# A fused adapter and attention block on one core: start of the first chunk, end of stage A, and the jobs of the first and last units placed anew

## The chip, the core and the metric

One core of a Trainium2 chip runs the whole program. The time is that of the device, in microseconds, from launch to end. TensorE (PE) multiplies, VectorE (DVE), ScalarE (ACT) and GpSimd (POOL) work on tiles of 128 partitions, SyncE (SP) issues nearly all DMA transfers. Each engine runs its own instructions in order and waits on semaphores for the others.

## The reference

x has 2 sequences of 1024 rows of 512 numbers. The adapters (LoRA) of 8 groups of 256 rows each are picked by `gate`.

```python
x = x + 0.5 * ffn(layernorm(x))      # layernorm(x) @ kernel + bias + own and shared low-rank terms
x = x + attention(layernorm(x))      # q, k, v, causal softmax with 32 heads of 16, output projection
x = x + 0.5 * ffn(layernorm(x))      # the same weights again

# the low-rank terms of group b
Ax = A_eff[b] @ x.T;  delta = B_eff[b] @ Ax      # A_eff, B_eff: gate-weighted sums over 16 adapters, rank 32
Ax_s = A_shared @ x.T;  delta += B_shared @ Ax_s
```

## The kernel before

Float32 precision is kept by splitting each operand into a high part, which ScalarE rounds ("hi"), and a low part, which VectorE makes as the difference ("lo" or "cut"). A product is three matmuls: hi by lo, lo by hi, hi by hi (`project`, L94).

The program has three stages, each a block of its own; between two blocks all engines meet.

**Stage A** goes over 4 chunks of 512 rows (4 tiles of 128): layernorm, first FFN (`ffn_base`, the low-rank `down` L104 and `up` L136), second layernorm, then the projections to v, q and k, stored to DRAM. `turn(i, n)` is the transposition of tile n by TensorE, followed by `turn_hi` on ScalarE and `turn_lo` on VectorE. In the first chunk the weights are split too, and the adapters are gated: `b_factors` and `a_factors` on TensorE, whose results ScalarE copies (`up_taken`, `down_taken`) and splits (`factor_a`, `factor_b`). `weights(2)` splits the V weights. The gated b factors go to DRAM and back (`b_scr`, `load_own_b`) before `factor_b` can split them.

**Stage B** goes over 16 units of 4 heads of one sequence. A unit is 20 rounds (k = 0 to 19) of two products K by Q, whose results ScalarE turns into exponentials (L1420); products with V (`values`, L1598) stand behind some rounds. Beside them TensorE computes, for the *next* unit, the scores from which VectorE takes the row maxima: 18 jobs (`RING`), each with its result in one of two places in PSUM (`place_of`: even and odd jobs), freed by VectorE's take (L1132, L1125, L1120). A *join* (L1141 to L1151, four short operations, 0.9 us) makes -max of one half of the rows (c = 0 or 1) from the takes so far. `neg_rows` on SyncE stores it, waits for that store, and loads it into two rows of the q pack of that unit; the first round of a unit waits for half 0, a later one for half 1. `BESIDE` says which job stands beside which round, `JOIN_AT` behind which job each join comes. For unit 0 the jobs (`FIRST`, same jobs, numbers 0 to 17) run in stage A, in the q and k products of the last chunk: behind product j (`FIRST_BEHIND`) or between its 12 matmuls (`FIRST_AMID`, by the number of matmuls done).

SyncE's order in a unit is: `neg_rows` of half 1, 13 loads of the packs of the unit after the next, stores of the last results, `neg_rows` of half 0 of the next unit, a store. All are in one DMA queue. Near the end, the sums of the exponentials of sequence 0 are inverted, stored and loaded again over 16 rows each (`load_reciprocals`, 8 DMAs of 128 KB): in the unit with two left (`left == WEIGHTS_LEFT`, unit 13 of 0 to 15). The last unit computes the output side of chunk 0 in between.

**Stage C** projects the attention results of the other 3 chunks and runs the second FFN. Its VectorE program begins with the reciprocal of the sums of sequence 1 (`turn_sums`, L187), which chunks 2 and 3 need.

Of the kernel before, what the change touches and what calls it, by code (L numbers as in the profile page):

```python
# [25 lines left out]
NI = D // P  # L26
# [307 lines left out]
def stage_a(nc, shared, w_ffn_raw, b_raw, x, wqT, wkT, wvT, bq, bk, bv, bo, gate, ffn_w, ffn_b, lora_a, lora_b,  # L334
# [6 lines left out]
    with ExitStack() as ctx:  # L341
# [240 lines left out]
        def _(act):  # L582
# [84 lines left out]
            for g in range(GC):  # L667
                act.activation(a_fac[:, g, :, 0, 1, :], as_in[:, :, :], ACT.Copy).then_inc(shared_hi.sem, 1)
            weights(2)
# [7 lines left out]
            turn_hi(0, 2)  # L677
            turn_hi(0, 3)
# [9 lines left out]
        def _(dve):  # L688
# [56 lines left out]
            def chunk(i, first, last):  # L745
# [30 lines left out]
                for j in range(2 * NI):  # L776
# [8 lines left out]
                    if last:  # L785
                        for n in FIRST_AT[j]:
                            take(FIRST[n], n, place_of(n), 0)
# [28 lines left out]
            turn_lo(0, 0)  # L816
            w_ffn_lo(2)
            w_ffn_lo(3)
            first_norm(1)
            norm_out(0, 0, 1, x_in[:, 1, :])  # L820
            first_norm(2)
            first_norm(3)
            turn_lo(0, 1)
            dve.wait_ge(*up_made[0])
            dve.tensor_copy(x1[:, 1, :], ps[:, 1, :]).then_inc(up_taken[1].sem, 1)
            norm_out(0, 0, 2, x_in[:, 2, :])
            norm_out(0, 0, 3, x_in[:, 3, :])
            for g in range(GC):
                dve.wait_ge(*shared_hi[g])
                dve.tensor_tensor(a_fac[:, g, :, 1, 1, :], as_in[:, :, :], a_fac[:, g, :, 0, 1, :].bitcast(F32),  # L830
                                  ALU.subtract).then_inc(shared_cut.sem, 1)
            weights(2)
# [5 lines left out]
            turn_lo(0, 2)  # L838
            turn_lo(0, 3)
# [8 lines left out]
        def _(pe):  # L848
# [12 lines left out]
            def ffn_base(i, t):  # L861
                pe.wait_ge(*t_cut[i * 2 * CT + t])
                pe.wait_ge(*qk_cut[i * 2 * NI - CT + t])
                project(pe, ps[:, 4 + t, :], rows(t), lambda h, ic: w_ffn[h][:, ic, :])

# [117 lines left out]
            pe.wait_ge(*wf_cut[NI - 1])  # L983

            def chunk(i, first, last):
                ffn_base(i, 0)
                if first:
                    b_factors()
                    turn(i, 1)
                    ffn_base(i, 1)  # L990
                    a_factors()
                    turn(i, 2)
                    turn(i, 3)
                    ffn_base(i, 2)
# [11 lines left out]
                else:  # L1006
                    turn(i, 2)
# [41 lines left out]
JOIN_AT = {0: DIAGONAL[0][-1], 1: DIAGONAL[1][-1]}  # L1049
# [11 lines left out]
for _s, _e, _pairs in EXPS:  # L1061
    if len(_pairs) == PAIRS:
        EXPS_LAST.append((_s, _e, _pairs))
    elif _e == 1:
# [10 lines left out]
          16: 16, 18: 17}  # L1075
# [6 lines left out]
FIRST_AMID = [{}, {}, {}, {6: (6,)}, {}, {}, {}, {4: (14, 15), 10: (16,)}]  # L1082
# [6 lines left out]
def place_of(n):  # L1089
    return n % PLACES  # L1090
# [157 lines left out]
def stage_b(nc, shared, q_scr, k_scr, v_scr, o_scr, begun, woT, x1_scr, out, start_c, scale):  # L1248
# [5 lines left out]
    with ExitStack() as ctx:  # L1254
# [67 lines left out]
        def _(sp):  # L1322
# [9 lines left out]
            def unit(u, r, i, first, left):  # L1332
# [7 lines left out]
                if not first:  # L1340
                    store(u - 1, 1)
                if left == 0:
# [12 lines left out]
                if left == WEIGHTS_LEFT:  # L1355
                    sp.wait_ge(*r_out[0])
                    load_reciprocals(sp, 0, 0, r_scr, r_in, o_loaded)
# [117 lines left out]
        def _(dve):  # L1475
            dve.memset(ps[:, O_BANK, :], 0.0).then_inc(o_clear.sem, 1)
            take = maxima_taker(dve, ps, tops)
# [501 lines left out]
```

## Time and profile before

| | us |
|---|---|
| median of three runs | 817.45 (812.65 to 818.35) |
| the profiled execution | 814.04 |
| its span, first to last instruction | 812.3 |
| TensorE busy | 753.2 (93%) |
| VectorE busy | 587.0 (72%) |
| ScalarE busy | 419.7 (52%) |
| GpSimd busy | 232.1 (29%) |
| mean granted TensorE clock | 0.973 of full speed |

Stage A runs from 0 to 253, stage B to 718, stage C to the end. The slices of the page show where the clock was granted in part:

```profile
PE   4899999999887999999999999999999899979997
PEclk9999999999996699999999999999999899999999
```

Each digit is a fortieth of the span, 20.3 us.

### The profile page before, as it was taken

Reading aid. Unit: us, or ns where it says so; the run is one execution under the profiler, and the core shown is the slowest. Engines: PE = TensorE matmul, PEld = TensorE weight load, DVE = VectorE, ACT = ScalarE, POOL = GpSimd, SP = SyncE. Lnnn points to the kernel's source line nnn. Section 1 sums busy time; section 2 is a strip of 40 time slices with the busy share of each in tenths; the row PEclk is TensorE's granted clock in tenths of the full one; section 3 lists DMA queues with packets and bytes.
Section 4 is the critical chain, followed back from the end, with each engine's and each line's share of the span. In section 5 each row is a group of like instructions: output and inputs, shape, how many; then the busy total and the mean of one; then the engine's idle time right before and its main releaser. Section 6 shows DMA issues by size and latency. Waiting matters only on the chain. (4 is left out here: it accounts for less than half of the span.)

```text
span 812.3 us, 16803 instructions
## 1 busy us (share of the span) xinstructions
PE 753.2 (93%) x5324; PEld 476.3 (59%) x5324; DVE 587.0 (72%) x848; ACT 419.7 (52%) x849; POOL 232.1 (29%) x436
## 2 busy tenths in 40 slices
PE   4899999999887999999999999999999899979997
PEld 3678888888655445444544455444544445658885
DVE  4768647576476688888888988898898775345763
ACT  2433232142012577877787778777788674422121
POOL 4344223342101023112321232213314522235541
PEclk9999999999996699999999999999999899999999
DMA  9845253351983755676558745775488404326811
GB/s 295 242 136 224 63 198 126 129 192 47 231 190 95 124 69 73 80 103 86 70 69 106 89 72 72 91 102 77 76 145 141 79 10 63 133 68 134 207 52 52
DMA packets 68573, 93.64 MB, mean 115 GB/s; under 512 B 29820, under 2 KB 30332, under 8 KB 68204
## 3 DMA queue, kind: packets, MB, share of 16 engines
q1 hardware_dynamic: 68236, 92.22, 54.5%
q10 hardware_dynamic: 288, 0.79, 0.5%
q8 instruction: 28, 0.46, 0.3%
q14 instruction: 21, 0.17, 0.1%
HBM read 57.48 MB, written 35.39 MB: 114 GB/s over the span
## 5 line engine op out<-in xcount | busy, mean ns | idle before, releaser
L1420 ACT ACTIVATE b_probs<-ps 128x512 f32<-128x512 f32 (+2 forms) x640 | 314.2, 559 | 114.2 <-PE ps L1582 111.7
L1132 DVE TENSOR_REDUCE top<-ps 128x2 f32<-128x1024 f32 (+2 forms) x256 | 228.6, 950 | 22.7 <-PE ps L1176 22.0
L1404 POOL TENSOR_SCALAR_AFFINE_SELECT b_probs<-b_probs 128x256 f32<-128x256 f32 x256 | 101.9, 409 | 357.9 <-ACT b_probs L1420 355.3
L1582 PE MATMUL ps<-early_q_pack,early_k_pack 50*128 50x512 f32 (+3 forms) x528 | 154.0, 414 | 2.4 <-ACT b_probs L1420 2.4
L1176 PE MATMUL ps<-early_k_pack,early_q_pack 48*128 48x512 f32 (+3 forms) x440 | 111.7, 382 | 20.2 <-DVE top L1132 15.2
L1176 PEld LDWEIGHTS ps<-early_k_pack,early_q_pack 48*128 48x128 f32 x440 | 65.3, 196 | 89.0 <-DVE top L1132 59.5
L1598 PE MATMUL ps<-b_probs,v_pack 128*17 128x512 f32 (+3 forms) x1056 | 114.5, 507 | 0.3
L1120 DVE TENSOR_REDUCE top<-ps 128x8 f32<-128x1024 f32 x64 | 77.3, 1223 | 40.1 <-PE ps L1191 40.0
L1582 PEld LDWEIGHTS ps<-early_q_pack,early_k_pack 50*128 50x128 f32 x528 | 73.4, 192 | 45.1 <-ACT b_probs L1420 37.7
L1582 PE MATMUL ps<-b_q_pack,b_k_pack 50*128 50x512 f32 (+3 forms) x240 | 69.9, 405 | 2.4 <-DMA b_q_pack<-neg_scr 2.4
L644 ACT ACTIVATE parts<-ps,a_b_qk 128x512 fp32r<-128x512 f32 x32 | 22.0, 689 | 89.9 <-PE ps L94 44.2
L1176 PE MATMUL ps<-b_k_pack,b_q_pack 48*128 48x384 f32 (+2 forms) x200 | 50.4, 365 | 6.7 <-DVE top L1132 6.7
L1598 PE MATMUL ps<-b_probs,b_v_pack 128*17 128x512 f32 (+3 forms) x480 | 51.8, 504 | 0.0
L1176 PEld LDWEIGHTS ps<-b_k_pack,b_q_pack 48*128 48x128 f32 x200 | 29.1, 185 | 38.0 <-DVE top L1132 27.4
L590 ACT ACTIVATE a_x_t<-ps 128x512 fp32r<-128x512 f32 x30 | 17.2, 596 | 58.3 <-PE ps L855 58.3
L1582 PEld LDWEIGHTS ps<-b_q_pack,b_k_pack 50*128 50x128 f32 x240 | 33.4, 187 | 20.5 <-ACT b_probs L1420 17.2
L524 POOL TENSOR_TENSOR a_var_eps<-a_moments,small 128x1 f32<-128x1 f32 x32 | 7.5, 236 | 113.3 <-DVE a_moments L694 113.3
L1186 PE MATMUL ps<-hide,pick 64*128 64x512 bf16 (+1 forms) x256 | 38.7, 338 | 0.4 <-DVE top L1132 0.4
L1125 DVE TENSOR_REDUCE top<-ps 128x4 f32<-128x1024 f32 x32 | 37.6, 1217 | 0.9 <-PE ps L1176 0.9
L1598 PEld LDWEIGHTS ps<-b_probs,v_pack 128*17 128x17 f32 x1056 | 17.8, 96 | 30.2 <-issue 15.7
L1793 ACT ACTIVATE early_q_pack<-ps 128x512 fp32r<-128x512 f32 x12 | 7.2, 598 | 53.2 <-PE ps L1909 53.2
L781 DVE SCALAR_TENSOR_TENSOR parts<-ps,a_b_qk,parts 128x512 fp32r<-128x512 f32 x32 | 23.8, 744 | 14.9 <-ACT parts L644 14.9
(176 smaller groups left out, 1206.0 us busy)
## 6 DMA issues: line engine op xcount, KB each, us to landing
early_q_pack<-q_scr SPq DMA_DIRECT2D x66, 128.0 KB, 5.3
q_scr<-parts SPq DMA_DIRECT2D x16, 512.0 KB, 2.8
k_scr<-parts SPq DMA_DIRECT2D x16, 512.0 KB, 2.8
early_k_pack<-k_scr SPq DMA_DIRECT2D x60, 128.0 KB, 5.9
v_scr<-a_v_tile SPq DMA_DIRECT2D x16, 272.0 KB, 2.2
a_x_in<-x SPq DMA_DIRECT2D x16, 256.0 KB, 2.7
x_scr<-a_x_b SPq DMA_DIRECT2D x16, 256.0 KB, 2.1
o_scr<-o_t SPq DMA_DIRECT2D x128, 32.0 KB
```

The lines of the kernel that those rows point to most:

```text
L590: act.activation(x_t[0][:, :, at:at + P], ps[:, 2 + n % 2, :].rearrange("p (c n) -> p c n", c=NI), ACT.Copy).then_inc(t_hi.sem, 1)
L644: act.activation(parts[:, j % QKBUF, 0, :], ps[:, 4 + j % 4, :], ACT.Identity, bias=b_qk[:, kq, j % NI:j % NI + 1]).then_inc(qk_hi.sem, 1)
L781: dve.scalar_tensor_tensor(out=parts[:, j % QKBUF, 1, :], in0=ps[:, 4 + j % 4, :], scalar=b_qk[:, j // NI, j % NI:j % NI + 1], in1=parts[: ...
L1120: dve.tensor_reduce(dst, banks.rearrange("p e (q n) -> p e q n", n=P), AX.X, ALU.max).then_inc(place_taken.sem, 1)
L1125: dve.tensor_reduce(dst, banks.rearrange("p r (c n) -> p r c n", c=2), AX.X, ALU.max).then_inc(place_taken.sem, 1)
L1132: last = dve.tensor_reduce(kinds(kind, 1, 1)[:, e, :, 0, q], banks[:, :, at:at + w], AX.X, ALU.max)
L1176: return pe.matmul(ps[:, 2 * place + r, at:at + w], packs[pack][0][rows_of(e, KROWS), c, r, q * P:(q + 1) * P], packs[pack][1][rows_of(e, ...
L1186: pe.matmul(to, pick[rows_of(e, HALF), (half + e) % 2, :], above.unsqueeze(1).to_broadcast([HALF, CT, P - a]), start=half == 0, stop=False)
L1404: pool.affine_select(out=diagonal, in_=diagonal, compare_op=ALU.is_ge, fill=0.0, base=0, pattern=[[0, PAIRS], [1, P]], channel_multiplier= ...
L1420: act.activation(probs[:, s % PBUF, e, pairs[0]:pairs[-1] + 1, 0:w], ps[:, exp_bank(r, j), 0:len(pairs) * w].rearrange("p (r n) -> p r n", ...
L1582: mm = pe.matmul(ps[:, exp_bank(r, j), n * w:(n + 1) * w], k_pack[r][rows_of(e, SROWS), pairs[n], kt * P:(kt + 1) * P], q_pack[r][rows_of( ...
L1598: mm = pe.matmul(ps[32 * h:32 * h + VC, O_BANK, skip:CH], v_pack[r][:, kt, h * VC:(h + 1) * VC], probs[:, s % PBUF, h % 2, h // 2, 0:CH - ...
```

## The change

Parts, in order of the program:

1. *First chunk.* ScalarE and VectorE make the parts of tiles 2 and 3 ahead of the split of the V weights. TensorE's first base product (`first_base`) takes its terms as hi by hi, lo by hi, hi by lo, and waits for each slice of the weights alone. Tile 1 is transposed ahead of `b_factors`, tiles 2 and 3 ahead of `a_factors`. VectorE norms tile 1 between the weight slices.
2. *End of stage A.* Jobs 14 and 15 stand behind 6 and 8 matmuls of the last k product, not both behind 4. The last job's take moves to the start of VectorE's block of stage B, with its join. There, TensorE's wait for the cleared bank moves from round 2 to 3, and that for the ones of the third pack to round 12.
3. *Each unit.* The join of half 0 comes behind job 10 instead of job 5 (of job 7 in `FIRST`); the last diagonal job stands at round 17 instead of 18.
4. *Unit 13.* SyncE loads the reciprocals ahead of `neg_rows` of half 0 of unit 14, not behind.
5. *Stage C.* `turn_sums` comes behind the second projection sum of the first chunk; VectorE's loop over the chunks is written out.

```diff
@@ scalar engine, first chunk
+            turn_hi(0, 2)
+            turn_hi(0, 3)
             weights(2)
...
             for g in range(GC):
                 factor_a(0, g)
-            turn_hi(0, 2)
-            turn_hi(0, 3)
@@ vector engine, first chunk
             turn_lo(0, 0)
+            first_norm(1)
             w_ffn_lo(2)
+            norm_out(0, 0, 1, x_in[:, 1, :])
             w_ffn_lo(3)
-            first_norm(1)
-            norm_out(0, 0, 1, x_in[:, 1, :])
...
+            turn_lo(0, 2)
+            turn_lo(0, 3)
             weights(2)
...
-            turn_lo(0, 2)
-            turn_lo(0, 3)
             factor_b(0, 0)
@@ tensor engine, first chunk
+            def first_base():
+
+                for n, (a, b) in enumerate([(0, 0), (1, 0), (0, 1)]):
+                    pe.wait_ge(*(t_hi[0], t_cut[0])[a])
+                    for ic in range(NI):
+                        pe.wait_ge(*(wf_hi[ic], wf_cut[ic])[b])
+                        pe.matmul(ps[:, 4, :], rows(0)(a, ic), w_ffn[b][:, ic, :], start=n == 0 and ic == 0, stop=False)
...
-                ffn_base(i, 0)
                 if first:
+                    first_base()
+                    turn(i, 1)
                     b_factors()
-                    turn(i, 1)
                     ffn_base(i, 1)
-                    a_factors()
                     turn(i, 2)
                     turn(i, 3)
+                    a_factors()
@@ tables
-JOIN_AT = {0: DIAGONAL[0][-1], 1: DIAGONAL[1][-1]}
+JOIN_AT = {0: FULL[4], 1: DIAGONAL[1][-1]}
...
-          16: 16, 18: 17}
+          16: 16, 17: 17}
...
-FIRST_AMID = [{}, {}, {}, {6: (6,)}, {}, {}, {}, {4: (14, 15), 10: (16,)}]
+FIRST_AMID = [{}, {}, {}, {6: (6,)}, {}, {}, {}, {6: (14,), 8: (15,), 10: (16,)}]
@@ sync engine, a unit of stage B
                 if not first:
                     store(u - 1, 1)
+                if left == WEIGHTS_LEFT:
+                    sp.wait_ge(*r_out[0])
+                    load_reciprocals(sp, 0, 0, r_scr, r_in, o_loaded)
...
-                if left == WEIGHTS_LEFT:
-                    sp.wait_ge(*r_out[0])
-                    load_reciprocals(sp, 0, 0, r_scr, r_in, o_loaded)
                 store(u, 0)
@@ vector engine, start of stage B
+            take = maxima_taker(dve, ps, tops)
+            take(FIRST[NF - 1], NF - 1, place_of(NF - 1), 0)
             dve.memset(ps[:, O_BANK, :], 0.0).then_inc(o_clear.sem, 1)
-            take = maxima_taker(dve, ps, tops)
@@ tensor engine, a unit of stage B
-                    if first and k == 2:
+                    if first and k == 3:
                         pe.wait_ge(*o_clear[0])
+                    if first and k == 12:
                         pe.wait_ge(*ones_in[2][0])
@@ vector engine, stage C
+                    if first and t == 1:
+                        turn_sums(dve, 1, sums, s_loaded, s_turned)
...
-            turn_sums(dve, 1, sums, s_loaded, s_turned)
-            with dve.Fori(0, NC - 1) as i:
-                chunk(i, False)
-            chunk(NC - 1, True)
+            for i in range(NC):
+                chunk(i, i == 0, i == NC - 1)
```

TensorE's instructions at the start of the program, before (L855 transposes a tile, L94 is a base product, L889 and L900 are `b_factors` and `a_factors`):

```order
L855 MATMUL ps<-ident,a_x_n 128x128 x4
L94 MATMUL ps<-w_ffn_lo,a_x_t 128x512 x4
L94 MATMUL ps<-w_ffn_hi,a_x_t 128x512 x8
L889 MATMUL ps<-adapters_b,a_spread 64x512 x4
L855 MATMUL ps<-ident,a_x_n 128x128 x4
L94 MATMUL ps<-w_ffn_lo,a_x_t 128x512 x4
L94 MATMUL ps<-w_ffn_hi,a_x_t 128x512 x8
L900 MATMUL ps<-a_spread,adapters_a 128x64 x16
L855 MATMUL ps<-ident,a_x_n 128x128 x8
L94 MATMUL ps<-w_ffn_lo,a_x_t 128x512 x4
L94 MATMUL ps<-w_ffn_hi,a_x_t 128x512 x8
L104 MATMUL ps<-a_x_t,a_fac 128x256 x16
```

and of the change (L857 transposes, L874 is the first base product, L899 and L910 the factors):

```order
L857 MATMUL ps<-ident,a_x_n 128x128 x4
L874 MATMUL ps<-w_ffn_hi,a_x_t 128x512 x8
L874 MATMUL ps<-w_ffn_lo,a_x_t 128x512 x4
L857 MATMUL ps<-ident,a_x_n 128x128 x4
L899 MATMUL ps<-adapters_b,a_spread 64x512 x4
L94 MATMUL ps<-w_ffn_lo,a_x_t 128x512 x4
L94 MATMUL ps<-w_ffn_hi,a_x_t 128x512 x8
L857 MATMUL ps<-ident,a_x_n 128x128 x8
L910 MATMUL ps<-a_spread,adapters_a 128x64 x16
L94 MATMUL ps<-w_ffn_lo,a_x_t 128x512 x4
L94 MATMUL ps<-w_ffn_hi,a_x_t 128x512 x8
L104 MATMUL ps<-a_x_t,a_fac 128x256 x16
```

The transposes of tile 1 and of tiles 2 and 3 each went ahead of the factors they stood behind.

VectorE from the takes of the last k product to the start of stage B, before (L1132 and L1120 take maxima, L1141 to L1151 are the join, L781 makes the low parts of a k tile, L341 ends the block, L1476 clears the bank):

```order
L1132 TENSOR_REDUCE top<-ps 128x2 x6
L1120 TENSOR_REDUCE top<-ps 128x2x4
L781 SCALAR_TENSOR_TENSOR parts<-ps,a_b_qk,parts 128x512
L1120 TENSOR_REDUCE top<-ps 128x2x4
L1141 TENSOR_REDUCE peak<-top 128x16
L1145 TENSOR_SCALAR neg<-peak 128x2x8
L1147 SCALAR_TENSOR_TENSOR neg<-peak,neg 128x2x8
L1151 STREAM_TRANSPOSE neg_top<-neg 128x32
L341 UNCONDITIONAL_BRANCH
L1474 UNCONDITIONAL_BRANCH
L1476 MEMSET ps 128x512
L1132 TENSOR_REDUCE top<-ps 128x2 x4
```

and of the change (L1143 and L1131 take, L1152 to L1162 join, L1489 clears):

```order
L1143 TENSOR_REDUCE top<-ps 128x2 x6
L1131 TENSOR_REDUCE top<-ps 128x2x4
L781 SCALAR_TENSOR_TENSOR parts<-ps,a_b_qk,parts 128x512
L341 UNCONDITIONAL_BRANCH
L1485 UNCONDITIONAL_BRANCH
L1131 TENSOR_REDUCE top<-ps 128x2x4
L1152 TENSOR_REDUCE peak<-top 128x16
L1156 TENSOR_SCALAR neg<-peak 128x2x8
L1158 SCALAR_TENSOR_TENSOR neg<-peak,neg 128x2x8
L1162 STREAM_TRANSPOSE neg_top<-neg 128x32
L1489 MEMSET ps 128x512
L1143 TENSOR_REDUCE top<-ps 128x2 x4
```

The last take and its join went from ahead of the block's end to behind it, and ahead of the clearing of the bank.

SyncE in unit 13, before (L194 and L196 store results, L1207 and L1213 are the two steps of `neg_rows` for unit 14, L209 loads the reciprocals):

```order
L1327 DMA v_pack<-v_scr 128x8x68
L194 DMA o_scr<-o_t 16x512 x4
L196 DMA s_scr<-o_t 4x512
L1207 DMA neg_scr<-neg_top 4x32x32
L1213 DMA b_q_pack<-neg_scr 2x1024 x2
L209 DMA r_in<-r_scr 16x4x512 x8
L194 DMA o_scr<-o_t 16x512 x4
```

and of the change (L1218 and L1224 are the two steps):

```order
L1338 DMA v_pack<-v_scr 128x8x68
L194 DMA o_scr<-o_t 16x512 x4
L196 DMA s_scr<-o_t 4x512
L209 DMA r_in<-r_scr 16x4x512 x8
L1218 DMA neg_scr<-neg_top 4x32x32
L1224 DMA b_q_pack<-neg_scr 2x1024 x2
L194 DMA o_scr<-o_t 16x512 x4
```

The eight loads of the reciprocals went ahead of both steps.

## Rows read from the trace of the kernel before

**Rows 1.** time line of TensorE, start: start us, us, engine, line, operation, [idle before, releaser]

```profile
29.23 1.19 PE L94 MATMUL ps<-w_ffn_lo,a_x_t 128*128 128x512 f32 x4 [2.92 <-DVE a_x_t L704]
...
32.12 2.05 PE L104 MATMUL ps<-a_x_t,a_fac 128*128 128x256 f32 x16
34.41 0.50 PE L136 MATMUL ps<-b_hi,a_h_t 128*128 128x512 f32 x1 [0.24 <-DVE a_h_t L129]
```

**Rows 2.** time lines of ScalarE, then VectorE, start

```profile
21.03 1.91 ACT L599 ACTIVATE a_w_v_hi<-a_w_v_raw 128x2048 fp32r<-128x2048 f32 x1 [2.07 <-DMA a_w_v_raw<-wvT]
...
25.71 2.28 DVE L713 SCALAR_TENSOR_TENSOR a_w_v_lo<-a_w_v_raw,a_w_v_hi 128x2048 fp32r<-128x2048 f32 x1
```

**Rows 3.** time line of TensorE, end of stage A and start of stage B

```profile
244.30 0.79 PE L1176 MATMUL ps<-early_k_pack,early_q_pack 48*128 48x384 f32 x8 [2.13 <-DVE top L1132]
...
253.83 0.65 PE L1176 MATMUL ps<-early_k_pack,early_q_pack 48*128 48x384 f32 x1 [3.33 <-PEq L341]
...
257.17 0.55 PE L1176 MATMUL ps<-early_k_pack,early_q_pack 48*128 48x256 f32 x1 [0.91 <-DMA b_k_pack<-ones]
...
259.12 1.91 PE L1598 MATMUL ps<-b_probs,v_pack 128*17 128x512 f32 x8
```

**Rows 4.** time line of VectorE, same place

```profile
251.10 1.22 DVE L1120 TENSOR_REDUCE top<-ps 128x8 f32<-128x1024 f32 x1
...
253.00 0.21 DVE L1151 STREAM_TRANSPOSE neg_top<-neg 128x32 f32<-128x32 f32 x1
```

**Rows 5.** time line of SyncE's DMA issues, same place

```profile
248.00 0.57 SPq L1213 DMA_DIRECT2D early_q_pack<-neg_scr  x2
```

**Rows 6.** windows: from:to, length, busy PE, PEld, DVE, ACT, POOL (instructions); then PEclk, DMA share, GB/s

```profile
253.00:254.00 1.00, 0.17 (x2) 0.20 (x3) 0.52 (x2) 0.00 (x0) 0.00 (x0) 0.50 0.50 186
...
280.00:281.00 1.00, 1.00 (x12) 0.36 (x9) 1.00 (x2) 1.00 (x3) 0.00 (x0) 0.91 0.30 68
```

**Rows 7.** waits of TensorE, 290 to 640: us in total, times, longest

```profile
PE ps L1176 <- DVE top L1132: 17.0, 43, 0.5
```

**Rows 8.** time line of VectorE, units 0, 4 and 5 of stage B

```profile
289.09 0.21 DVE L1141 TENSOR_REDUCE peak<-top 128x16 f32<-128x48 f32 x1
...
395.11 0.21 DVE L1141 TENSOR_REDUCE peak<-top 128x16 f32<-128x48 f32 x1
...
409.51 2.36 DVE L1132 TENSOR_REDUCE top<-ps 128x2 f32<-128x1024 f32 x2 [0.28 <-PE ps L1176]
...
421.45 0.21 DVE L1141 TENSOR_REDUCE peak<-top 128x16 f32<-128x48 f32 x1
```

**Rows 9.** time line of SyncE's DMA issues, units 13 and 14

```profile
625.75 0.56 SPq L1207 DMA_DIRECT2D neg_scr<-neg_top  x1
631.37 0.53 SPq L1213 DMA_DIRECT2D b_q_pack<-neg_scr  x2
631.95 4.82 SPq L209 DMA_DIRECT2D r_in<-r_scr  x8
...
642.81 0.53 SPq L1213 DMA_DIRECT2D b_q_pack<-neg_scr  x2
```

**Rows 10.** window of 1 us in unit 14

```profile
641.00:642.00 1.00, 1.00 (x10) 0.31 (x9) 1.00 (x2) 0.00 (x0) 0.77 (x2) 1.00 0.28 66
```

**Rows 11.** time line of TensorE, starts of units 14 and 15

```profile
633.50 0.49 PE L1582 MATMUL ps<-b_q_pack,b_k_pack 50*128 50x512 f32 x1
...
644.62 0.50 PE L1582 MATMUL ps<-b_q_pack,b_k_pack 50*128 50x512 f32 x1 [2.36 <-DMA b_q_pack<-neg_scr]
...
664.89 0.50 PE L1582 MATMUL ps<-early_q_pack,early_k_pack 50*128 50x512 f32 x2
```

**Rows 12.** time lines at stage C: VectorE, then TensorE

```profile
724.27 1.75 DVE L187 RECIPROCAL sums<-sums 128x256 f32<-128x256 f32 x1 [8.32 <-DMA sums<-s_scr]
...
726.20 1.07 PE L94 MATMUL ps<-w_out_hi,early_q_pack 128*128 128x512 f32 x4
730.50 0.93 PE L1909 MATMUL ps<-ident,c_x_n 128*128 128x128 f32 x4 [3.23 <-DVE c_x_n L1852]
```

More of the change, by code:

```diff
@@ L786, in chunk @@
                         for n in FIRST_AT[j]:
-                            take(FIRST[n], n, place_of(n), 0)
+                            if n < NF - 1:
+                                take(FIRST[n], n, place_of(n), 0)
                     if not last and j < CT:
@@ L823, in _ @@
             turn_lo(0, 1)
+            norm_out(0, 0, 2, x_in[:, 2, :])
+            norm_out(0, 0, 3, x_in[:, 3, :])
             dve.wait_ge(*up_made[0])
             dve.tensor_copy(x1[:, 1, :], ps[:, 1, :]).then_inc(up_taken[1].sem, 1)
-            norm_out(0, 0, 2, x_in[:, 2, :])
-            norm_out(0, 0, 3, x_in[:, 3, :])
             for g in range(GC):
@@ L982, in _ @@
             turn(0, 0)
-            pe.wait_ge(*wf_cut[NI - 1])
             def chunk(i, first, last):
-                ffn_base(i, 0)
                 if first:
+                    first_base()
+                    turn(i, 1)
                     b_factors()
-                    turn(i, 1)
                     ffn_base(i, 1)
-                    a_factors()
                     turn(i, 2)
                     turn(i, 3)
+                    a_factors()
                     ffn_base(i, 2)
@@ L1006, in chunk @@
                 else:
+                    ffn_base(i, 0)
                     turn(i, 2)
@@ L1853, in norm_out, with chunk @@
                                   ALU.subtract, ALU.mult).then_inc(norm_ok.sem, 1)
-            def chunk(i, last):
+            def chunk(i, first, last):
                 for g in range(GC):
```

## Prediction

> **What bounds the kernel now.** I read the busy time by slice first: TensorE works nearly everywhere, so a change can only pay where TensorE stands still or runs at its lower clock. The time line of TensorE shows five such places, in order of the program.
>
> At the start, TensorE waits 2.92 us at 29.23 for the split x tile 2, then does both low-rank products ("down", L104) from 32.12 and the first "up" (L136) at 34.41 [rows 1]. ScalarE had to wait until 21.03 for the V weights to land, and the high parts of tiles 2 and 3 stood behind that in its program; VectorE split the V weights at 25.71 and tile 2 only behind that [rows 2].
>
> At the end of stage A, TensorE waits 2.13 us at 244.30 for maxima, 3.33 us at 253.83 for the block boundary, and 0.91 us at 257.17 for ones that only the third pack needs; the first products with V of unit 0 come at 259.12 [rows 3]. The last take of maxima (251.10) and the transpose that ends its join (253.00 + 0.21) are the last work ahead of that boundary [rows 4]. The row of -max for half 0 of unit 0 is sent on at 248.00, in time for this start [rows 5].
>
> The windows tell the clock: it is at 0.50 (1.2 GHz) at 253 and comes back at 280, with 26 rows of 0.50 between, although TensorE is busy there [rows 6]. What it had done before it fell was to stand still.
>
> In the middle, TensorE waits on VectorE's maxima 43 times, 17.0 us in all over 13 units, 1.3 us each [rows 7]. A join of half 1 at 395.11 and the next at 421.45 give the unit's period, 26.34 us. Unit 0 took from 253.83 to the join at 289.09, 35.3 us. VectorE idles 0.28 us ahead of jobs 10 and 11 [rows 8].
>
> Near the end of stage B (unit 13), SyncE sends -max for unit 14, half 0, at 625.75 and can go on only at 631.37, because the packs ahead of it in the queue must drain. Then come the 8 loads of reciprocals (631.95, 4.82 us to issue), and the next row of -max (half 1) goes on at 642.81 [rows 9]. At 641 to 642 the DMA engines fall idle: share 0.28 [rows 10]. Unit 14 starts at 633.50, stands still for 2.36 us at 644.62 for that row, and unit 15 starts at 664.89: 31.4 us instead of 26.3 [rows 11].
>
> At the start of stage C, VectorE takes the reciprocal of the sums at 724.27, ahead of everything else. TensorE has its first three projections done soon after 726.20 + 1.07 and waits 3.23 us, until 730.50, for the first normed tile [rows 12].
>
> **The change, part by part.**
>
> *Start, -5.3 us.* The high parts of tiles 2 and 3 now stand ahead of the V weights on ScalarE and VectorE, the first base product takes its terms as their operands come, and the a-factor products stand behind the transposes. So base product 2 is done before down(0) can run, and what ends last is the V weights: high part from 21.03 + 1.91 = 22.94 [rows 2], low part + 2.28 = 25.2, then the split a factors, 0.5: 25.8. GpSimd's bias sums run beside that and may stretch VectorE's work by 1 us. I take down(0) at 26.3 instead of 32.12 [rows 1], 5.8. The b factors are the next to be late: ScalarE splits them until about 27.3 and then takes h, so up(0) comes near 29.1 instead of 34.41, which leaves 5.3. The loads of the b factors stand in the queue behind the V weights, so they come at the same time as before. The bounds are 4.0 (VectorE stretched further) and 6.3. Up to the end of stage A all else follows TensorE, so it keeps.
>
> *End of stage A, -3.5 us.* Jobs 14, 15 and 16 are spread (behind products 6, 8 and 10 instead of 4, 4 and 10), so each finds its place of PSUM free: of the wait of 2.13 some 0.3 are left; the join moved behind job 10 takes about 0.8 of it back, ahead of jobs 12 and 13. The last take (1.22) and join (0.9) go behind the boundary. Then the last cut of stage A is near 248.6, SyncE is free at 249.1 and TensorE starts near 249.8 instead of 253.83 [rows 3, 4]. A new wait stands there: the -max row sent on at 248.00 + 0.57 [rows 5] lands at about 250.1 (1.8 us from issue to TensorE going on, as 642.81 to 644.62 in [rows 9, 11]). VectorE has the take, the join and the clearing of the bank (0.48) to do before it takes job 0, until 253.5, and job 1 until 254.7; round 3 follows, and the products with V come at 255.6 instead of 259.12. The wait for the ones (0.91) is moved to round 12 and costs nothing there. Bounds 2 and 5.
>
> *The clock behind it, -4.0 us.* Unit 0 lost 35.3 - 26.3 = 9.0, less the 0.9 for the ones: 8 us, the price of 27 us at 1.2 GHz, 0.3 us for each [rows 3, 6, 8]. Standing still is now in pieces (2 us around the boundary, then 1.4 and 0.6) and some 4 us shorter. Whether the clock falls and when it returns no row decides; I take half of the price, bounds 0 and 8.
>
> *Each unit of stage B, +1.6 us.* The join of half 0 goes from behind job 5 to behind job 10, and the last diagonal job from round 18 to 17. Without the join, takes 6 and 7 end 0.9 earlier and round 9 comes 0.77 earlier, 0.12 of it from the diagonal job. Then take 11 waits for the join, and VectorE's slack there is 0.28 [rows 8]: round 13 needs its place and waits 0.89. Net +0.12 in each of 13 units. The sum of the waits [rows 7] would change its place, not its size. Bounds -0.5 and +0.9 a unit in the extreme; I take +/-0.25 for the range.
>
> *Unit 13 to 14, +6.3 us.* The 8 loads of reciprocals are now issued ahead of the -max rows of unit 14, half 0. They are issued from 625.75 on, but the queue is full of packs until about 630; in the trace of before they kept the DMA engines busy from 633 to 641.3 [rows 9, 10], 8.3 us. So they drain at about 638.4, the small store behind them is seen 1.5 us later (641.3 to 642.81), at 639.9, and TensorE goes on 1.8 us after that, at 641.8. It is wanted at 633.5 [rows 11]. The start of unit 14 waits 8.3 us. The wait of half 1 (2.36) goes. Unit 14 lost 31.4 - 26.3 = 5.1 before; now 8.3 and a fall of the clock, for which I take 3: 11.4 - 5.1 = +6.3. Bounds: -5.1 (the row slips through) and +11.
>
> The Trainium skill (DMA: Bandwidth & Descriptors, on HWDGE ordering) says that each DMA engine consumes its descriptors in ring order, and that completion is still not first-in first-out for an issuing engine. By the first half this stall is certain; by the second a small store could be seen before the large ones ahead of it, and the sum would be 794 instead of 806. The trace has the small store behind the large loads, at 631.37 and 642.81 [rows 9].
>
> *Stage C, -3.4 us.* The reciprocal moves behind the second projection sum. Norm 0 is then ready at about 726.6, before the third projection ends, so the 3.23 us wait [rows 12] goes, and with it the slow clock behind it: the first base product comes 4.5 us earlier. But the reciprocals leave 2.35 us later (728.4 instead of 726.02), so the scaled results of the next chunk hold its first projection for about 1 us. Bounds 2.4 and 4.5. The loop written out instead of looped changes no row that I can price.
>
> **Sum.** 814.04 - 5.3 - 3.5 - 4.0 + 1.6 + 6.3 - 3.4 = 805.7; I say 806. The profiled execution's time is 3.4 us below the median of the three, 817.45.
>
> **Rivals.**
> - *The stall at unit 14 does not come*, because the store slips through or the packs drain earlier. For it: the reciprocals finish earlier for those who need them. Against: 631.37 and 642.81 [rows 9]. 805.7 - 8.3 - 3 = 794. Chance 0.15.
> - *The clock does not fall at the end of stage A, or comes back soon.* For it: less standing still at once. Against: at 644.62 a wait of 2.36 was enough for a fall, and busy rows at 253 to 280 did not bring it back [rows 6]. The other half of the price: 801.7. Chance 0.15. The Trainium skill (TensorE: Matmul & The Clock Gate, Part 1) has sustained matmul activity release the throttle, which speaks for this case; the 26 rows do not agree.
> - *Slower: the join behind job 10 costs its whole 0.9 in each unit* and round 9 gains nothing, since ScalarE or the next products hold it. Place: round 13 of 13 units; 13 x 0.9 = 11.7 instead of 1.6, so 815.8, above the profiled run. It decides from a net cost of 0.76 a unit on ((814.04 - 805.7 + 1.6) / 13). Against: the waits at jobs 8 and 9 are real [rows 7]. Chance 0.08.
> - *The boundary does not gain*: another engine ends stage A last. 809.2, with a smaller start gain 811. Chance 0.12.
> - My forecast, with 800 to 813 of its own: 0.50.
>
> **Numbers.** The range 796 to 816 leaves out the ends of the first and third rivals. A measurement of this kernel tells about 1% from no change, 8.2 us: faster means below 809.3. Of my forecast three quarters lie there (0.38), with the first two rivals 0.68, less a little for the spread of the median: 0.64. Within 1%: 0.31. Slower by over 1%: 0.05, the slow end of the join rival with a long slow clock in unit 14.
>
> **What would show it.** Down(0) near 26 and the first up near 29; stage B's first round near 244 (249.8 less 5.3), the first products with V near 250; a round 13 with a wait near 0.9 in each unit and none at jobs 8 and 9 over 0.5; SyncE's -max row for unit 14 waiting about 9 us behind the reciprocals, and TensorE standing still about 8 us at the start of unit 14; no gap behind the third projection of stage C. What would make it wrong: no gap at unit 14, a period that differs from 26.4 by over 0.3, or a clock that stays up.

## The result, and the profile after

| | before | changed |
|---|---|---|
| median of 20 executions each, in turn on the same chips | 813.17 (803.46 to 821.01) | 818.26 (808.51 to 829.54) |
| the profiled execution | 814.04 | 808.83 |
| its mean granted TensorE clock | 0.973 | 0.985 |

The ratio is 1.0072, with a 95% interval of 1.004 to 1.0104: 5.9 us more (3.3 to 8.5), where the prediction had 8 us less than the profiled execution. The changed kernel is a little slower, and 818 lies above the range of 796 to 816. Here and in the experiments a ratio leaves out the slow executions of a kernel, those over 1.5% above its fastest, and a median does not, so that the two can differ by some tenths of a per cent.

The profiled execution of the changed kernel needs a caution. At 808.83 us it is the second shortest of its 20, and its clock of 0.985 is high; the longest took 829.54 us at a clock of 0.958. Read alone, it would tell that the change gains 5 us. It says where time goes in each stage, but not how much of it the median has in the stages with a fall of the clock. This is taken up with the experiments.

**Start.** Time line of TensorE, the rows that answer to [rows 1] (start us, us, engine, line, operation, idle before and releaser):

```profile
26.20 1.15 PE L104 MATMUL ps<-a_x_t,a_fac 128*128 128x256 f32 x8 [0.66 <-DVE a_fac L119]
...
29.06 0.50 PE L136 MATMUL ps<-b_hi,a_h_t 128*128 128x512 f32 x1 [0.38 <-DVE a_h_t L129]
```

The first down is 5.9 us earlier than in [rows 1], the first up 5.35, almost to the tenth what the step said. In the 14 profiles of this document, the experiments included, the first up stands at 34.3 to 37.2 us with the old start (five profiles, 35.6 on average) and at 29.1 to 30.7 with the new one (nine, 29.9): 5.6 us.

**End of stage A.** The same view, for [rows 3]. Ahead of it stands the first k product of the last chunk, in the kernel before and in the changed one:

```profile
229.78 1.18 PE L960 MATMUL ps<-a_x_t,a_w_k_hi 128*128 128x512 f32 x4
```

```profile
227.18 1.20 PE L970 MATMUL ps<-a_x_t,a_w_k_hi 128*128 128x512 f32 x4
...
238.60 0.73 PE L1187 MATMUL ps<-early_k_pack,early_q_pack 48*128 48x512 f32 x4 [0.81 <-DVE top L1143]
...
248.02 0.66 PE L1187 MATMUL ps<-early_k_pack,early_q_pack 48*128 48x384 f32 x1 [2.02 <-PEq L341]
...
251.63 0.58 PE L1187 MATMUL ps<-early_k_pack,early_q_pack 48*128 48x256 f32 x1 [1.18 <-DVE top L1143]
...
254.04 1.91 PE L1610 MATMUL ps<-b_probs,v_pack 128*17 128x512 f32 x8
```

The wait of 2.13 us is gone and 0.81 stands ahead of it, behind the join; the boundary costs 2.02 instead of 3.33. But the take, the join and the clearing that moved behind the boundary make TensorE wait 1.18 us inside unit 0, so the first products with V come 6.0 us behind the start of stage B, where they came 5.3 behind it before. They are 5.1 us earlier than in [rows 3], no more than the start alone gave. But of the start's lead only 2.6 us were left at the first k product (229.78 - 227.18) in this pair of executions. From there to the first products with V it is 26.9 us, before 29.3: these parts do gain, 2.5 us.

**A steady unit.** Waits of TensorE from 280 to 630 us, for [rows 7] (us in total, times, longest):

```profile
PE ps L1187 <- DVE top L1143: 20.0, 40, 1.6
...
PE ps L1594 <- ACT b_probs L1431: 7.9, 13, 0.7
```

The second row is new: before, such a wait came to 0.2 us in the same stretch. Here are all the waits of one unit in TensorE's time line, and VectorE's joins of half 1 that bound it, for [rows 8]:

```profile
385.42 0.43 PE L1594 MATMUL ps<-early_q_pack,early_k_pack 50*128 50x128 f32 x3 [0.63 <-ACT b_probs L1431]
...
390.00 0.38 PE L1187 MATMUL ps<-early_k_pack,early_q_pack 48*128 48x256 f32 x1 [0.37 <-DVE top L1143]
...
397.97 0.50 PE L1187 MATMUL ps<-early_k_pack,early_q_pack 48*128 48x512 f32 x1 [0.31 <-DVE top L1143]
...
403.85 0.50 PE L1187 MATMUL ps<-early_k_pack,early_q_pack 48*128 48x512 f32 x1 [0.83 <-DVE top L1143]
```

```profile
384.78 0.21 DVE L1152 TENSOR_REDUCE peak<-top 128x16 f32<-128x48 f32 x1
...
411.78 0.21 DVE L1152 TENSOR_REDUCE peak<-top 128x16 f32<-128x48 f32 x1
```

The unit takes 27.00 us instead of 26.34. The wait of 0.83 at round 13 is the one that the prediction had at 0.89. That of 0.63 at round 19, for ScalarE, it did not have. The scores of rounds 18 and 19 are only 256 and 128 wide, so their products are done before ScalarE has freed the places that round 19 needs. Before, the last diagonal job stood beside round 18 and filled that time.

**Unit 13 to 14.** Time line of SyncE's DMA issues, for [rows 9], then two rows of TensorE's, for [rows 11]:

```profile
619.98 3.80 SPq L209 DMA_DIRECT2D r_in<-r_scr  x8
623.82 0.55 SPq L1218 DMA_DIRECT2D neg_scr<-neg_top  x1
632.72 0.55 SPq L1224 DMA_DIRECT2D b_q_pack<-neg_scr  x2
```

```profile
621.67 0.49 PE L1187 MATMUL ps<-b_k_pack,b_q_pack 48*128 48x512 f32 x1 [1.59 <-DVE top L1143]
...
634.55 0.50 PE L1594 MATMUL ps<-b_q_pack,b_k_pack 50*128 50x512 f32 x1
```

The row of -max waits 8.9 us (623.82 to 632.72) behind the reciprocals, as forecast. Yet unit 14 starts at 634.55 without a wait. With a period of 27.0 it would have been due near 630: unit 13 was itself late, by the stall of 1.59 us at 621.67 and a fall of the clock behind that. This execution hides the stall behind another delay; the experiments show it bare.

**Stage C.** Time lines of VectorE and of TensorE, for [rows 12]:

```profile
724.04 1.75 DVE L187 RECIPROCAL sums<-sums 128x256 f32<-128x256 f32 x1
```

```profile
716.17 1.19 PE L94 MATMUL ps<-w_out_lo,early_q_pack 128*128 128x512 f32 x4 [1.33 <-POOLq L85]
...
746.23 1.19 PE L94 MATMUL ps<-w_out_lo,early_q_pack 128*128 128x512 f32 x4 [1.69 <-DVE c_y L1851]
```

Between these two rows TensorE has no wait in its time line: the gap of 3.23 us behind the third projection is gone. One of 1.69 is new at the next chunk.

### The profile page after: what moved, and what is told of

It is laid out like the page before. It is cut to its first block and busy times, and to the rows that moved or that the text cites. A ratio compares the mean times of both kernels' runs of the same rounds, so it can differ in the third digit from the quotient of the medians.

```text
span 807.1 us, 16770 instructions
## 1 busy us (share of the span) xinstructions
PE 742.5 (92%) x5324; PEld 473.3 (59%) x5324; DVE 585.5 (73%) x848; ACT 420.3 (52%) x849; POOL 236.3 (29%) x436
## 3 DMA queue, kind: packets, MB, share of 16 engines
q1 hardware_dynamic: 68236, 92.22, 54.4%
## 5 line engine op out<-in xcount | busy, mean ns | idle before, releaser
L1143 DVE TENSOR_REDUCE top<-ps 128x2 f32<-128x1024 f32 (+2 forms) x256 | 230.9, 951 | 37.6 <-PE ps L1187 37.4
L1187 PEld LDWEIGHTS ps<-early_k_pack,early_q_pack 48*128 48x128 f32 x440 | 63.4, 190 | 88.7 <-DVE top L1143 61.7
L1610 PE MATMUL ps<-b_probs,v_pack 128*17 128x512 f32 (+3 forms) x1056 | 112.8, 500 | 0.6
L1131 DVE TENSOR_REDUCE top<-ps 128x8 f32<-128x1024 f32 x64 | 75.8, 1220 | 22.9 <-PE ps L1202 21.8
L1594 PE MATMUL ps<-b_q_pack,b_k_pack 50*128 50x512 f32 (+3 forms) x240 | 68.9, 395 | 3.5 <-ACT b_probs L1431 3.4
L1197 PE MATMUL ps<-hide,pick 64*128 64x512 bf16 (+1 forms) x256 | 42.7, 335 | 0.4 <-DVE top L1143 0.4
L781 DVE SCALAR_TENSOR_TENSOR parts<-ps,a_b_qk,parts 128x512 fp32r<-128x512 f32 x32 | 23.8, 745 | 16.4 <-ACT parts L644 16.1
L730 DVE TENSOR_TENSOR a_v_tile<-ps,a_biases 128x512 f32<-128x512 f32 x16 | 11.0, 690 | 33.1 <-DMA v_scr<-a_v_tile 27.8
```

What stands on the lines that cost most here:

```text
L781: dve.scalar_tensor_tensor(out=parts[:, j % QKBUF, 1, :], in0=ps[:, 4 + j % 4, :], scalar=b_qk[:, j // NI, j % NI:j % NI + 1], in1=parts[: ...
L1131: dve.tensor_reduce(dst, banks.rearrange("p e (q n) -> p e q n", n=P), AX.X, ALU.max).then_inc(place_taken.sem, 1)
L1143: last = dve.tensor_reduce(kinds(kind, 1, 1)[:, e, :, 0, q], banks[:, :, at:at + w], AX.X, ALU.max)
L1187: return pe.matmul(ps[:, 2 * place + r, at:at + w], packs[pack][0][rows_of(e, KROWS), c, r, q * P:(q + 1) * P], packs[pack][1][rows_of(e, ...
L1197: pe.matmul(to, pick[rows_of(e, HALF), (half + e) % 2, :], above.unsqueeze(1).to_broadcast([HALF, CT, P - a]), start=half == 0, stop=False)
L1594: mm = pe.matmul(ps[:, exp_bank(r, j), n * w:(n + 1) * w], k_pack[r][rows_of(e, SROWS), pairs[n], kt * P:(kt + 1) * P], q_pack[r][rows_of( ...
```

## The experiments

Two theories for the slowdown. **D**: the last diagonal job at round 17 costs its wait for ScalarE in each unit. **J**: the join behind job 10 costs it. Beside them **R**: the reciprocals ahead of the -max row cost a stall and a slow clock, in most executions more than in the profiled one; its rival **N**: the profiled execution is typical.

**1. Diagonal job back.**

```diff
-          16: 16, 17: 17}
+          16: 16, 18: 17}
```

> The changed kernel with the last diagonal job back at round 18; the join stays behind job 10. Theory D (the diagonal job at round 17 leaves rounds 18 and 19 back to back, and round 19's product waits 0.63 to 0.69 us for ScalarE in each unit): the waits of TensorE for b_probs at round 19 go, the period of a unit falls from 27.0 to about 26.4 us, 13 to 14 units give 8 us, and the ratio to the kernel before falls from 1.007 to about 0.997. Theory J (the join behind job 10, with its 0.83 us wait at round 13, is what costs): the period stays at 26.9 to 27.0, the ratio at 1.005 to 1.010.

Measured: ratio 1.001 (0.9973 to 1.0047), joins at 382.96 and 409.40: 26.44 us a unit, with no wait for ScalarE at round 19. By the period D holds and J falls; the ratio is a little above the 0.997 that D gave. TensorE's time line also shows what the profiled execution of the change hid, at the first round of unit 14:

```profile
628.68 0.79 PE L1594 MATMUL ps<-b_q_pack,b_k_pack 50*128 50x512 f32 x1 [4.09 <-DMA b_q_pack<-neg_scr]
```

**2. Join back.**

```diff
-JOIN_AT = {0: FULL[4], 1: DIAGONAL[1][-1]}
+JOIN_AT = {0: DIAGONAL[0][-1], 1: DIAGONAL[1][-1]}
```

> The changed kernel with the join of half 0 back behind the last diagonal job of half 0 (job 5, in the first unit job 7); the last diagonal job stays at round 17. Theory D: the wait for ScalarE at round 19 stays, only the waits for VectorE change their places (0.8 at round 13 becomes 0.3 to 0.5 at rounds 8 and 9), period 26.9 to 27.1 us, ratio near 1.007. Theory J: the 0.83 us wait goes, period near 26.4, ratio near 0.997.

Measured: ratio 1.0204 (1.014 to 1.0268). The period is 26.93 (386.95 to 413.88), so the join is worth 0.07 us a unit, and J falls again. The ratio is above what either theory said: units 13 and 14 took 70.0 us together, 58.8 in the profiled change. TensorE has two stalls there, 3.84 us at 636.26 for the row of -max and a second one for VectorE's maxima, behind a slow join in unit 14 (TensorE's and VectorE's time lines):

```profile
652.03 0.50 PE L1187 MATMUL ps<-early_k_pack,early_q_pack 48*128 48x512 f32 x1 [1.86 <-DVE top L1143]
```

```profile
649.43 1.20 DVE L1158 SCALAR_TENSOR_TENSOR neg<-peak,neg 128x16 fp32r<-128x16 f32 x1
```

The clock is at 0.50 from 636 to 646 and at 0.51 from 653 to 670, a fall for each. Run 12 has the same pair of stalls, 6.46 and 1.90 us.

**3. Both back.**

```diff
-JOIN_AT = {0: FULL[4], 1: DIAGONAL[1][-1]}
+JOIN_AT = {0: DIAGONAL[0][-1], 1: DIAGONAL[1][-1]}
...
-          16: 16, 17: 17}
+          16: 16, 18: 17}
```

> The changed kernel with both old places: last diagonal job at round 18 and join behind job 5. Both theories: period 26.3 to 26.4 us as before; start, end of stage A and stage C keep their gain, so the ratio is 0.985 to 0.997. If the ratio is above 1.0 although the period is 26.3, the cost lies outside the steady units: in the stall and the slower clock of units 13 and 14, or in the clock at the end of stage A.

Measured: ratio 1.0032 (1.0001 to 1.0062) at a steady period of 26.33 (its mean in the table below is higher, as three units in which the clock fell took 27.5 to 29.6). So the second case of the expectation came: part of the cost lies outside the steady units. TensorE's time line at the start of unit 14, and windows behind it (from:to, length, busy PE, PEld, DVE, ACT, POOL, then PEclk, DMA share, GB/s):

```profile
635.61 0.79 PE L1594 MATMUL ps<-b_q_pack,b_k_pack 50*128 50x512 f32 x1 [5.36 <-DMA b_q_pack<-neg_scr]
```

```profile
635.00:645.00 10.00, 9.39 (x59) 5.21 (x61) 4.93 (x6) 4.97 (x11) 1.63 (x4) 0.50 0.14 32
645.00:655.00 10.00, 9.83 (x64) 4.67 (x62) 8.38 (x9) 4.44 (x10) 6.50 (x8) 0.50 0.02 4
655.00:665.00 10.00, 10.00 (x50) 4.02 (x49) 6.23 (x6) 7.15 (x15) 0.00 (x0) 0.59 0.07 16
```

A stall of 5.36 us is followed by some 28 us at 1.2 GHz, with TensorE busy: the two units take 68.9 us instead of 52.7.

**4. The kernel before, with the diagonal job at round 17 alone.**

```diff
-          16: 16, 18: 17}
+          16: 16, 17: 17}
```

> The kernel before with the last diagonal job at round 17 instead of 18 and nothing else. Theory D: a wait of about 0.6 us for ScalarE ahead of round 19's product in each unit, period 26.9 to 27.0 instead of 26.34, 15 units, ratio about 1.010. Theory J: period 26.3 to 26.4, ratio 1.000 within 0.003.

Measured: ratio 1.0069 (1.0031 to 1.0107), period 26.95 (394.48 to 421.43), and in TensorE's time line:

```profile
395.12 0.44 PE L1582 MATMUL ps<-early_q_pack,early_k_pack 50*128 50x128 f32 x3 [0.63 <-ACT b_probs L1420]
```

One number in a table makes the kernel before slower by 5.6 us (2.5 to 8.7).

**5. The change with the reciprocals back.**

```diff
-                if left == WEIGHTS_LEFT:
-                    sp.wait_ge(*r_out[0])
-                    load_reciprocals(sp, 0, 0, r_scr, r_in, o_loaded)
...
+                if left == WEIGHTS_LEFT:
+                    sp.wait_ge(*r_out[0])
+                    load_reciprocals(sp, 0, 0, r_scr, r_in, o_loaded)
                 store(u, 0)
```

> The changed kernel with the reciprocals of unit 13 back behind the -max row of unit 14, half 0. Theory R (the reciprocals ahead of that row delay it by about 9 us, TensorE stands still for 4 to 5 us at the start of unit 14 and runs at its lower clock for up to 30 us behind that; in the profiled execution of the changed kernel this was hidden because unit 13 itself was 4 us late): the stall at the start of unit 14 goes, the 2.4 us wait for the row of half 1 comes back, units 13 and 14 take 5 to 10 us less than in the runs with the stall, and the ratio is near 1.000 instead of 1.007. Rival N (the profiled execution of the changed kernel is typical, and the stall costs nothing): ratio 1.005 to 1.010.

Measured: 0.9983 (0.9948 to 1.0017), the units 13 and 14 in 56.7 us, and no stall at the start of unit 14. N falls.

**6 and 7. Three places back, and two of them (the join left behind job 10).** The edits are those of 1, 2 and 5, and those of 1 and 5.

> The changed kernel with three places as before: last diagonal job at round 18, join behind job 5, reciprocals behind the -max row. Start, end of stage A and stage C stay changed. Theory R: no stall over 3 us at the start of unit 14, two joins of half 1 around it 58 us apart instead of 69, so about 9 us less than with the first two places alone: ratio 0.985 to 0.993. Rival N: ratio 1.003 as with the first two alone, the cost of which would then be elsewhere.

> The changed kernel with the last diagonal job at round 18 and the reciprocals behind the -max row; the join stays behind job 10. The join costs 0.06 to 0.1 us a unit in steady units by the runs so far, about 1 us in all. Theory R: ratio 0.985 to 0.995. If the later join makes the -max row late in units with pack loads ahead of it, the unit boundaries would show waits for b_q_pack from neg_scr, and the ratio would be above that of the version with all three places back by more than 0.002.

Measured: 0.988 (0.9828 to 0.9931) and 0.9855 (0.9815 to 0.9895), medians 800.61 and 800.9 us beside 812.41 of the kernel before. Both beat both kernels, that of before by 1.2 and 1.45%. Between them the place of the join makes no difference that these runs can tell.

**8. The reciprocals in unit 14.** As 6, and the loads there:

```diff
                 neg_rows(sp, u, r, 1, tops, packs)
+                if left == SCALED_LEFT:
+                    sp.wait_ge(*r_out[0])
+                    load_reciprocals(sp, 0, 0, r_scr, r_in, o_loaded)
```

> As the version with all three places back, but the 8 loads of the reciprocals are issued in unit 14, behind the -max row of its half 1, where the DMA share is 0.08 and no -max row is wanted for 10 us. Theory R: neither the stall at the start of unit 14 nor the 2.4 us wait of half 1 comes; the two units take 54 us instead of 58, ratio 0.980 to 0.988, 3 to 5 us below the version with the reciprocals behind the first row. Rival: GpSimd gets the reciprocals 5 us later and the last unit waits for the scaled results of chunk 0, so no gain, ratio 0.988 to 0.995.

Measured: 0.9868 (0.9819 to 0.9917). The two units took 54.4 us, the least of all, but the total is no lower than in 6. The rows of SyncE's issues and of GpSimd's use of what they load:

```profile
632.41 3.61 SPq L209 DMA_DIRECT2D r_in<-r_scr  x8
```

```profile
642.20 4.99 POOL L226 TENSOR_TENSOR o_in<-o_in,r_in 128x512 f32<-128x512 f32 x4 [4.99 <-DMA r_in<-r_scr]
```

GpSimd waits 5 us for them, but TensorE's time line shows no wait for the scaled results in the last unit, so the rival did not come either. At 0.7 us (55.1 against 54.4) the gain is below what the interval resolves: the place is as good as the old one, not shown to be better.

**9 to 12. Single parts on the kernel before.** 9 has the hunks of the first chunk, 10 the last take and its join behind the boundary, the spread jobs and the two moved waits, 11 the moved reciprocal of the sums and the written-out loop, 12 the reciprocals ahead of the -max row. Their core lines:

```diff
@@ 9
+            turn_hi(0, 2)
+            turn_hi(0, 3)
             weights(2)
@@ 10
+                            if n < NF - 1:
+                                take(FIRST[n], n, place_of(n), 0)
...
+            take(FIRST[NF - 1], NF - 1, place_of(NF - 1), 0)
             dve.memset(ps[:, O_BANK, :], 0.0).then_inc(o_clear.sem, 1)
@@ 11
+                    if first and t == 1:
+                        turn_sums(dve, 1, sums, s_loaded, s_turned)
@@ 12
                     store(u - 1, 1)
+                if left == WEIGHTS_LEFT:
+                    sp.wait_ge(*r_out[0])
+                    load_reciprocals(sp, 0, 0, r_scr, r_in, o_loaded)
```

> The kernel before with the first chunk's new order alone. The prediction's term is -5.3 us: first down near 26 and first up near 29 us, ratio near 0.9935. In the profiled execution of the changed kernel the lead was 5.3 us at 50 us and 2.6 us at 227 us; if that loss belongs to this part (the last chunk waits for something that comes at its own time), the ratio is near 0.997.

Measured: 0.9958 (0.9916 to 0.9999), that is -3.4 us (-6.8 to -0.1). In its profile the first down is at 28.30 and the first up at 30.66, 3.8 us ahead of [rows 1] and later than the expected 26 and 29: ahead of that down stands a wait of 2.16 us for VectorE's split of the a factors, where the changed kernel had 0.66.

> The kernel before with the end of stage A alone changed: jobs 14 and 15 spread, the last take and its join behind the boundary, the wait for the cleared bank at round 3 and that for the ones at round 12; the join of half 0 stays behind job 7. The prediction's terms are -3.5 for the boundary and -4.0 for the clock behind it: block of stage B from about 250 instead of 253.8, first products with V near 255.5, ratio 0.990. If the slow clock behind the boundary stays as long as before, ratio 0.996.

Measured: 0.9969 (0.9931 to 1.0008), -2.5 us (-5.6 to +0.6). The clock is low from 253 to 273 us, before it was from 253 to 280: near the expectation's last sentence, 0.996.

> The kernel before with the reciprocal of the sums behind the second projection sum of stage C, and its loop written out, alone. The prediction's term is -3.4 us: no 3.2 us gap behind the third projection, a wait of about 1 us for the scaled results later, ratio 0.9955 to 0.9965. If the wait only moves, ratio 1.000.

Measured: 1.0027 (0.9988 to 1.0066), though its median, 809.27, is below that of the kernel before, 810.62. Inconclusive: the ratio and the medians point opposite ways. The interval, -1.0 to +5.4 us, speaks against the -3.4 of the term and holds no change. From its first projection to the end stage C takes 92.9 us (712.20 to 805.1), before 93.5 (718.84 to 812.3), in the changed kernel 90.9. Over all 14 profiles it is 93.1 on average with the old stage C (five) and 91.4 with the new one (nine): -1.6.

> The kernel before with the reciprocals of unit 13 ahead of the -max row, alone. Theory R: the row goes on 8.9 us behind its store instead of 5.6, TensorE stands still 4 to 5 us at the start of unit 14 and has its lower clock behind it, the wait of 2.4 us for half 1 goes: 5 to 10 us longer, ratio 1.006 to 1.012. Rival: the two stalls trade places, ratio 1.000 to 1.003.

Measured: 1.0117 (1.004 to 1.0193), +9.5 us (3.2 to 15.6). Time lines of SyncE and of TensorE:

```profile
629.66 0.55 SPq L1207 DMA_DIRECT2D neg_scr<-neg_top  x1
638.47 0.55 SPq L1213 DMA_DIRECT2D b_q_pack<-neg_scr  x2
```

```profile
640.29 0.79 PE L1582 MATMUL ps<-b_q_pack,b_k_pack 50*128 50x512 f32 x1 [6.46 <-DMA b_q_pack<-neg_scr]
```

The row waits 8.8 us, TensorE 6.46, and the two units take 69.8 us where the kernel before took 58.3. The median of its six executions, 826.15, is 15.5 us above that of the kernel before, more than the ratio tells.

**All profiled executions side by side.** "Unit 0" runs from the first product of stage B to the join of half 1; "period" is the mean of the 12 units behind it; "two units" is the distance between the joins of half 1 around units 13 and 14, some 600 to 660 us; "stall" is TensorE's wait at the start of unit 14.

| | ratio | unit 0 | period | two units | stall |
|---|---|---|---|---|---|
| before | 1 | 35.3 | 26.47 | 58.3 | none |
| changed | 1.0072 | 28.7 | 27.02 | 58.8 | none |
| 1, diagonal back | 1.001 | 30.0 | 26.53 | 63.7 | 4.09 |
| 2, join back | 1.0204 | 30.7 | 26.96 | 70.0 | 3.84 |
| 3, both back | 1.0032 | 34.0 | 26.89 | 68.9 | 5.36 |
| 4, before, diagonal at 17 | 1.0069 | 30.7 | 27.17 | 56.1 | none |
| 5, reciprocals back | 0.9983 | 31.9 | 27.03 | 56.7 | none |
| 6, three back | 0.988 | 32.1 | 26.57 | 55.1 | none |
| 7, diagonal, reciprocals back | 0.9855 | 33.2 | 26.54 | 58.8 | none |
| 8, reciprocals in unit 14 | 0.9868 | 34.2 | 26.57 | 54.4 | none |
| 9, start alone | 0.9958 | 29.5 | 26.56 | 55.0 | none |
| 10, end of A alone | 0.9969 | 34.1 | 26.47 | 55.0 | none |
| 11, stage C alone | 1.0027 | 29.0 | 26.47 | 58.8 | none |
| 12, reciprocals first alone | 1.0117 | 29.5 | 26.57 | 69.8 | 6.46 |

Four pairs differ by the diagonal job alone: before and 4 (+0.7%), 1 and changed (+0.6), 3 and 2 (+1.7), 7 and 5 (+1.3). Four differ by the reciprocals alone: before and 12 (+1.2%), 5 and changed (+0.9), 6 and 3 (+1.5), 7 and 1 (+1.6). Their means are 1.1% or 9 us, and 1.3% or 10.5 us. On average each of the two edits costs more than the whole change, 0.7%: the rest of the change gains. Runs 1 to 4, 5 to 8 and 9 to 12 were made on three different chips, each beside the kernel before, so that the two ratios of a pair are often from two chips; all eight differences have the same sign, but a single one is known to some 0.5% only.

## Why the prediction was wrong

**Start, -5.3: right** in mechanism and size (5.35 in the profile, 5.6 over all of them; alone -3.4, -6.8 to -0.1). It keeps: at the first k product of the last chunk the profiles with the new start are 5.7 us ahead on average.

**End of stage A, -3.5: right in direction, mis-sized.** The waits moved as said, but the wait of 1.18 us behind VectorE's moved work and the 0.7 us more up to the products with V take part of it back. From the first k product of the last chunk to those products the five profiles with the old boundary (before, 4, 9, 11, 12) take 27.9 to 30.5 us, 29.3 on average, the nine with the new one 26.5 to 27.6, 26.9 on average: -2.4, as run 10 has it alone (-2.5, -5.6 to +0.6).

**The clock behind it, -4.0: wrong.** The clock falls in all 14 profiles. It is low behind the boundary for 10 to 27 us with the old one (16 on average) and for 10 to 21 with the new one (17). From the first products with V to the join of half 1 of unit 0 the five take 25.5 us on average and the nine 26.0 (single profiles 22.6 to 30.0). The profile of before, from which the term was worked out, has the longest of all, 30.0 us there with a clock that was low for 27. The term took the length of one fall, which differs from execution to execution, as the price of a gap. No gain shows here.

**Each unit of stage B, +1.6: the step that failed.** "The last diagonal job from round 18 to 17" was priced by what it does at round 9, 0.12 us. What it leaves behind was not: no job beside round 18, so round 19 waits 0.63 us for ScalarE. The join itself was priced rightly: +0.06 to 0.1 a unit between 1 and 3 or 2 and the change in steady units, against +0.12 said. A steady unit costs +0.67 instead of +0.12, and the period moved by over 0.3, which the prediction had named as a sign of being wrong. Over the 12 units behind unit 0 that is 6.6 us by the profiles (324.25 - 317.62). The trace of before could have told: there four exponentials of ScalarE near the end of a unit take 1.68 us in one piece (from 419.44), and TensorE's products for rounds 18 and 19 begin at 418.90 and 419.98, with the diagonal job between them to fill the time. The slower rival (0.9 each unit, above 0.76 it decides) came close in price but by another mechanism and at another round.

**Unit 13 to 14, +6.3: right in mechanism, mis-sized.** The row's wait behind the reciprocals is 8.5 to 8.9 us in the five profiles with the reciprocals first (changed, 1, 2, 3, 12); the stall, where it shows, is 3.8 to 6.5 us instead of 8.3, since the queue drained earlier than said, but what comes behind it, mainly the slow clock, costs 7 to 12 us and not 3 (two units less 52.7 to 53.9 us less the stall, in 1, 2, 3 and 12). Alone it is +9.5 (3.2 to 15.6). The first rival, that the store slips through, fell in every profile with the reciprocals first. The Trainium skill (DMA: Bandwidth & Descriptors, on HWDGE ordering) has descriptors consumed in ring order; by that rule, the trace agrees, with 8.9 us for a small store behind eight loads of 128 KB against 5.6 without them [rows 9]. Its other half, that completion is not first-in first-out, did not help the small store here.

**Stage C, -3.4: open in size.** The gap of 3.23 us went, and one of 1.4 to 2.4 us came at the next chunk, not the 1 us said. The average over the profiles, -1.6, is taken below; run 11 can't tell it from nothing.

With these numbers the sum is -5.6 - 2.4 + 0 + 6.6 + 9.5 - 1.6 = +6.5 beside +5.9 (3.3 to 8.5) measured; that they come so close is in part luck, as run 12 alone has its 9.5 from 3.2 to 15.6. The forecast had -8.3, nearly 15 us less. Of these 5.0 are the wait at round 19, 4.0 the clock taken from one long fall, 3.2 the price of the stall at unit 14, 1.8 stage C and 1.1 the boundary. "Slower by over 1%" had a chance of 0.05; the result lies within 1%, at 0.31.

What stays open: why 2, with the join back, is 1.3% above the changed kernel, while 3 is only 0.2% above 1. The profile of 2 has a second stall in unit 14 (1.86 us at 652.03) and a second fall of the clock, which those of 3 and of the change have not, but these are one execution of each.

## What to carry to other kernels

When a filler job moves by one slot in a hand-made schedule, price the slot it leaves as well as the one it enters: look for the engine whose work the job was covering, here ScalarE behind two short products. Don't issue large loads ahead of a small transfer that an engine waits for in the same queue; the wait costs its own length and then the slow clock behind it. Where the clock falls, read its length from several executions before making a term of it. And measure a part from a point just ahead of it: here a stretch further up in stage A differed by 2.6 us between the first two profiles, as much as the boundary was worth.

## What the runs showed of the hardware that was not expected

**A small operation of VectorE waits for the whole of a GpSimd operation.** In unit 13 the join behind job 10 falls on GpSimd's split of the output weights. The time lines of VectorE and of GpSimd in the changed kernel:

```profile
619.00 1.27 DVE L1158 SCALAR_TENSOR_TENSOR neg<-peak,neg 128x16 fp32r<-128x16 f32 x1
```

```profile
618.95 1.28 POOL L1391 TENSOR_TENSOR w_out_lo<-w_out_raw,w_out_hi 128x512 fp32r<-128x512 f32 x1 [1.19 <-ACT w_out_hi L1442]
```

L1158, which takes 0.17 us elsewhere, takes 1.27 and ends with GpSimd's operation that began 0.05 us ahead of it (619.00 + 1.27 and 618.95 + 1.28). It reads both its inputs (`peak`, `neg`) from SBUF, as GpSimd's operation does. That delay, with the join itself, is the stall of 1.59 us at 621.67, and both stand in all four profiles of kernels with the late join (changed, 1, 5, 7: 1.27 to 1.28 us, stalls of 1.59 to 1.61). The early join has it too, but in unit 14: in run 2 this operation takes 0.18 us in unit 13 and 1.20 at 649.43, beside three of GpSimd's multiplications with the reciprocals (L226, 3.74 us from 648.08), ahead of the stall at 652.03. The Trainium skill (SBUF — State Buffer, "Who interferes with whom") says that a VectorE instruction with two SBUF inputs contends with a GpSimd instruction that reads SBUF; the trace agrees, with 1.1 us.

**A busy TensorE can stay at 1.2 GHz for long.** In run 3 it was 94 to 100% busy from 635 to 665 us and had 0.50, 0.50 and 0.59 of its clock, after a wait of 5.36 us; busy means here that a matmul was under way, not that the engine was at its peak. In the Trainium skill (TensorE: Matmul & The Clock Gate, Part 1) sustained matmul activity releases the throttle; these windows do not agree that being busy is enough.
